# Initial state of a state-space layer: the lift of softplus split between ScalarE and GpSimd

**Profiler page.** One profiled execution on the slowest core, in us unless ns is written; L12 is line 12 of the kernel. 1 busy time (PEld: TensorE's weight loads), 2 busy tenths in 40 slices (PEclk: granted clock), 3 DMA queues, 4 the chain that ended last, 5 costly groups with the idle time before them and its releaser, 6 DMA issues.

```text
span 1484.3 us, 22901 instructions; the slowest of 8 cores (1451.8 to 1484.3 us)
## 1 busy us (share of the span) xinstructions
PE 1346.1 (91%) x8556; PEld 732.1 (49%) x8556; DVE 1235.5 (83%) x1242; ACT 1042.8 (70%) x1684; POOL 542.2 (37%) x486
## 2 busy tenths in 40 slices
PE   7879899999999999999989977899979888689997
PEld 3434334444443444433333325676556665567875
DVE  5678979999899999997786779998889989686754
ACT  3567858878778687785675857889888797772221
POOL 3220211202112021120120129887799888670000
PEclk9989999999999999998887888999999999899999
DMA  5301202111112010110000006333245466210101
GB/s 140 104 26 30 72 15 65 37 56 45 44 32 70 22 58 15 58 51 15 22 1 30 1 26 173 107 115 104 63 126 178 118 190 182 57 51 0 58 15 43
DMA packets 53934, 97.00 MB, mean 65 GB/s; under 512 B 6368, under 2 KB 10592, under 8 KB 53824
## 3 DMA queue, kind: packets, MB, share of 16 engines
q1 hardware_dynamic: 53824, 95.54, 21.6%
HBM read 91.26 MB, written 4.26 MB: 64 GB/s over the span
## 4 chain that ended last, share of the span: by engine, by line
PE 49%; DVE 24%; ACT 9%; issue 8%; POOL 8%; DMA 1%; SPq 0%; DVEq 0%; POOLq 0%; ACTq 0%
PE psum L2104 9%; PE psum L2118 9%; DVE pre_p L1641 8%; PE psum L2036 7%; POOL dbu L1039 6%; DVE h L1491 6%; PE psum L2241 4%; PE psum L2267 4%; DVE pre_x L1602 3%; PE psum L2061 3%; PE psum L2050 2%; PE psum L1970 2%; PE psum L2080 2%; ACT ch L1103 2%; PE psum L1976 2%
## 5 line engine op out<-in xcount | busy, mean ns | idle before, releaser
L1641 DVE TENSOR_TENSOR pre_p<-pre_p,psum 128x2048 f32<-128x2048 f32 x192 | 437.5, 2280 | 91.5 <-ACT pre_p L1267 89.0
L1267 ACT ACTIVATE pre_p<-psum 128x1024 f32<-128x1024 f32 x384 | 373.0, 1026 | 126.7 <-PE psum L2104 125.6
L1491 DVE TENSOR_TENSOR_SCAN h<-psum,carry,dbu 128x512 f32<-128x512 f32 x256 | 316.6, 1271 | 44.9 <-ACT psum L1090 28.0
L1039 POOL TENSOR_TENSOR dbu<-dtx,bb 128x1024 f32<-128x1024 f32 x128 | 303.8, 2374 | 1.9 <-DMA bb<-b_rows 1.5
L2104 PE MATMUL psum<-diag_a,pre_r 32*128 32x512 f32 x1536 | 262.0, 673 | 13.5 <-ACT pre_p L1267 13.5
L2118 PE MATMUL psum<-pre_p,pre_z 128*32 128x256 f32 x3072 | 203.0, 409 | 14.6 <-DVE pre_p L1641 14.6
L1970 PE MATMUL psum<-ident,h 128*128 128x128 f32 x1024 | 159.5, 285 | 58.7 <-ACT ch L1103 32.8
L1090 ACT ACTIVATE psum<-dt,aneg 128x512 f32<-128x512 f32 x256 | 181.1, 709 | 44.6 <-DVE h L1491 41.9
L1103 ACT ACTIVATE ch<-psum,ct 128x256 f32<-128x256 f32 x436 | 185.4, 487 | 33.5 <-PE psum L1970 33.2
L962 POOL TENSOR_TENSOR pre_e<-pre_e,pre_rounded 128x384 f32<-128x384 f32 x64 | 69.1, 1080 | 370.5 <-ACT pre_e L1259 370.4
L2036 PE MATMUL psum<-pre_xt,win 128*128 128x387 f32 x512 | 188.8, 513 | 14.1 <-DMA pre_xt<-x_pre 5.3
(11 more groups left out here) (140 smaller groups left out, 1601.8 us busy)
## 6 DMA issues: line engine op xcount, KB each, us to landing
bb<-b_rows SPq DMA_DIRECT2D x128, 256.0 KB, 3.9
win<-w_in SPq DMA_DIRECT2D x96, 256.0 KB, 2.7
piece<-w SPq DMA_DIRECT2D x8, 1024.0 KB, 6.6
raw<-w SPq DMA_DIRECT2D x8, 1024.0 KB, 8.2
pre_xt<-x_pre SPq DMA_DIRECT2D x7, 774.0 KB, 5.1
wout<-w_out SPq DMA_DIRECT2D x8, 256.0 KB, 5.5
xres<-x_tm SPq DMA_DIRECT2D x2, 1024.0 KB, 8.5
x<-xres SPq DMA_DIRECT2D x2, 1024.0 KB, 6.4
```

The lines of the kernel that those rows point to most:

```text
L1039: nc.gpsimd.tensor_tensor(dbu[:, u % 2, :, :], dtx[:, pair(q), :], bb[:, u % BB_RING:u % BB_RING + 1, :].to_broadcast([P, 2, TC]), ALU.mul ...
L1267: nc.scalar.activation(to, ARG_HALF[half], ACT.Exp).then_inc(exp_done, 1)
L1491: nc.vector.tensor_tensor_scan(h[:, H_SLOT[u], j, :], DA[j][:, :], dbu[:, u % 2, j, :], carry[:, c.par, n, i:i + 1], ALU.mult, ALU.add).th ...
L1641: nc.vector.tensor_tensor(weights, weights, dtx_t.unsqueeze(2).broadcast_to([P, 4, NS, ROWS]), ALU.mult)\
```

**Timings so far.**

| what | us |
|---|---|
| time, median of 3 runs | 1464.81 (1462.29 to 1466.17) |
| profiled execution, span of its slowest core (core 3) | 1484.3 |
| spans of the eight cores in it | 1451.8 to 1484.3 |
| VectorE busy in that span | 1235.5 (83%) |
| TensorE matmul busy | 1346.1 (91%) |
| ScalarE busy | 1042.8 (70%) |
| GpSimd busy | 542.2 (37%) |

**Reference program.**

```python
xz = einsum('bld,ed->ble', hidden_states, in_proj_w); x, z = split(xz)
x = silu(causal_conv(x, conv_w) + conv_b)                  # 4 taps
dt, Bm, Cm = split(einsum('bld,ed->ble', x, x_proj_w))      # 64, 16, 16
dt = softplus(einsum('blr,dr->bld', dt, dt_proj_w) + dt_proj_b)
A = -exp(A_log)
def step(h, inp):                                          # over 4,096 tokens
    dA_t, dBu_t, c_t = inp                                 # exp(dt*A), dt*B*x, C
    h = dA_t * h + dBu_t
    return h, einsum('bdn,bn->bd', h, c_t)
y = (ys + x * D) * silu(z)
x = layernorm(hidden_states + y @ out_proj_w.T)
x = layernorm(x + ffn(x))                                  # ternary weights
```

**Modification.** ScalarE's copy of v out of the PSUM bank, with the bias, becomes a relu. VectorE's max-and-add (line 1615) goes; GpSimd adds e to the relu in a new function, placed in GpSimd's program order at the step at which VectorE rounds. VectorE's sum now waits for that addition too; ScalarE's logarithm, which overwrites e, waited for the lift already.

```diff
+            def pre_lift(m, i):
+
+                b = m * NB + i
+                pool.wait_ge(pre_e_ready, b + 1)
+                pool.wait_ge(pre_read["dt"], b + 1)
+                nc.gpsimd.tensor_tensor(pre_dt(m, i), pre_dt(m, i), pre_e[:, b % E_RING, :], ALU.add).then_inc(pre_lifted, 1)
...
             for i in range(FIRST_DT + 1):
                 if i < FIRST_DT:
+                    pre_lift(0, i)
                     pre_excess(0, i)
                 if i:
                     pre_make_dtx(0, i - 1)
...
+                if s in ROUND_STEP:
+                    pre_lift(*ROUND_STEP[s])
                 if s in EXCESS_STEP:
                     pre_excess(*EXCESS_STEP[s])
...
-                nc.scalar.activation(pre_dt(m, i), bank, ACT.Identity, bias=bdt[:, i:i + 1]).then_inc(pre_read["dt"], 1)
+                nc.scalar.activation(pre_dt(m, i), bank, ACT.Relu, bias=bdt[:, i:i + 1]).then_inc(pre_read["dt"], 1)
...
-            def pre_round_lift(m, i):
+            def pre_round(m, i):
...
-                dve.wait_ge(pre_read["dt"], b + 1)
-                nc.vector.scalar_tensor_tensor(pre_dt(m, i), pre_dt(m, i), 0.0, pre_e[:, b % E_RING, :], ALU.max, ALU.add)\
-                    .then_inc(pre_lifted, 1)
...
             def pre_sum(m, i):
...
+                dve.wait_ge(pre_lifted, b + 1)
                 dve.wait_ge(pre_excess_ready, b + 1)
```

More of the change, by code:

```diff
@@ L1649, in _ @@
                 if i < FIRST_DT:
-                    pre_round_lift(0, i)
+                    pre_round(0, i)
                 if i and i - 1 < FIRST_DT:
@@ L1664, in _ @@
                 if s in ROUND_STEP:
-                    pre_round_lift(*ROUND_STEP[s])
+                    pre_round(*ROUND_STEP[s])
                 if s in SUM_STEP:
```

**Outcome.** Run time stayed within half a per cent, up by 0.22%.

The changed kernel takes 1467.99 us (median of 20 runs) against 1465.01 us for the kernel before (median of 20 runs beside it). The ratio is 1.0022, with a 95% interval of 1.0016 to 1.0028: slower by about 3 us, a small difference, but outside the noise. The prediction was 1458 us, with 1448 to 1468 as the range.

A forecast was written before the change was run, and what follows sets the result against it. TensorE and VectorE were taken as both nearly full up to about 650 us, TensorE alone bounding after. VectorE's saving of 10 us less 3 us of collisions with GpSimd gave -7, so 1458 us, range 1448 to 1468.

The forecast's parts named there:

- TensorE and VectorE are both nearly full, and the chain passes between them: Up to about 650 us: TensorE busy 96 to 97 us in each 100, VectorE 93 to 96, waits passing between them.
- After 650 us TensorE bounds alone: After about 650 us: TensorE at 98 against VectorE's 78, so what VectorE saves there is worth nothing.
- 12.9 us of the chain in the middle: From 180 to 640 us: 2.8% of 460 us was counted as VectorE's saving on the chain of waits.
- 10 of these 16 are won: Of 16 us saved on the chain, 10 us count, because TensorE takes over before all of it is won.
- 3.4 us are on the chain at the start: At the start: 4.8% of its 70 us was counted as VectorE's saving on the chain of waits.
- An addition on GpSimd takes about 1.0 us and the relu as long as the copy: 64 GpSimd additions take 64 us, off the path except for slowing VectorE; the relu costs what the copy cost.
- Collisions cost 3 us on the chain: Additions reaching past the weighing slow VectorE operations that read only SBUF: 3 us on the chain.
- The way to the other side: Collisions outweigh the 44 us saved, with a longer start: about 1470 us; chance of slower 0.12.
- the longer way through GpSimd before step 0: Ahead of step 0: a longer way through GpSimd, part of the slower case of about 1470 us, not sized separately.
- 51 us of collisions: If most additions fall beside convolution taps, sums or roundings, 64 cost VectorE up to 0.8 us each, against 44 saved.

**Why the prediction was wrong.**

The forecast was 1458 us, 7 us faster; measured were 1467.99 against 1465.01 us, slower by 0.22%. The main cause is that TensorE's work, and not VectorE's, sets the length of the stage, so the freed VectorE time won 1.7 us in its middle, and no more than 2.4 us with the lift taken off every engine. Against that, the additions on GpSimd cost about 1 us net at the start, and on the slowest cores of the profiled execution about 6 us more were spent at the end, where TensorE's clock was at its half for longer.

Here the lift is VectorE's max-and-add, which the change takes away; the additions are those that GpSimd makes in its place. The weighing is VectorE's multiplication of 128x2048, one in each of the stage's 192 steps; the middle of the stage is its steps 24 to 160, its start is what lies ahead of step 0, its end the steps 160 to 191.

- *TensorE and VectorE are both nearly full, and the chain passes between them.* Right as a reading, and misleading as a price. TensorE was busy 387 of 400 us both before and after. With the lift taken off every engine, the 136 steps in the middle of the stage still took 542.2 us on average, against 544.6 before, and the kernel took 0.9984 of its time (0.9966 to 1.0002).
- *After 650 us TensorE bounds alone, at 98 us in 100 against VectorE's 78.* Misread. The row is of a core whose clock was at 0.83 in that stretch. On core 0 of the same execution, at a clock of 1.00, it was 97 against 94, as in the stretches ahead of it:

```profile
650.00:750.00 100.00, 97.25 (x707) 39.61 (x699) 93.50 (x91) 77.32 (x104) 17.11 (x21) 1.00 0.06 17
```

  The sum took nothing from this stretch, so the figure of 1458 did not suffer from it.
- *12.9 us of the chain in the middle and 3.4 us at the start lie on the lift; 10 of these 16 are won.* This is the step that failed. The share that a line has on the chain of waits was here a loose upper bound, with a second engine full to within 3%: once the lift was gone, VectorE waited longer for the exponential (54.1 us from 125 to 740 us on core 2 of the changed kernel, 36.6 us on core 5 before), and TensorE's lines took over the chain. In the middle 1.7 us were won in place of 12.9 or of the larger part of it. When half of the input projection was left out, so that TensorE had room, the same move was worth 10.2 us; at equal time of TensorE's clock at its half it was 4.5 us. So the move is worth more where VectorE bounds, but even there the 10 us were not shown for the work alone.
- *3.4 us are on the chain at the start.* Also failed: the start became 1.0 us longer (32.9 to 33.9 us). Without any addition it took 31.7 us, so VectorE's saving was there, 1.2 us, and the additions cost 2.3. With the five first lifts put back on VectorE it took 33.0. Where it is lost shows in the order of time around the last two of them, VectorE and GpSimd of core 7 before and then of core 3 after, which began the part 0.2 us later (start, duration):

```profile
61.87 1.01 DVE L1630 TENSOR_TENSOR_SCAN pre_r<-ones_pair,pre_r 128x384 f32<-128x384 f32 x1
62.80 3.00 DVE L1602 SCALAR_TENSOR_TENSOR pre_x<-pre_xz,cw,pre_x 128x384 f32<-128x384 f32 x3
...
67.23 1.49 POOL L962 TENSOR_TENSOR pre_e<-pre_e,pre_rounded 128x384 f32<-128x384 f32 x1 [1.85 <-ACT pre_e L1259]
...
67.85 3.21 DVE L1602 SCALAR_TENSOR_TENSOR pre_x<-pre_xz,cw,pre_x 128x384 f32<-128x384 f32 x3
68.68 1.31 POOL L969 TENSOR_TENSOR pre_x<-pre_x,pre_r 128x384 f32<-128x384 f32 x1
...
70.98 0.35 DVE L1612 TENSOR_SCALAR pre_rounded<-pre_e 128x384 f32<-128x384 f32 x1
71.25 0.56 DVE L1615 SCALAR_TENSOR_TENSOR pre_r<-pre_r,pre_e 128x384 f32<-128x384 f32 x1
```

```profile
61.68 1.18 POOL L963 TENSOR_TENSOR pre_r<-pre_r,pre_e 128x384 f32<-128x384 f32 x1
62.06 1.62 DVE L1638 TENSOR_TENSOR_SCAN pre_r<-ones_pair,pre_r 128x384 f32<-128x384 f32 x1
...
63.60 3.77 DVE L1612 SCALAR_TENSOR_TENSOR pre_x<-pre_xz,cw,pre_x 128x384 f32<-128x384 f32 x3
...
68.28 1.55 POOL L969 TENSOR_TENSOR pre_e<-pre_e,pre_rounded 128x384 f32<-128x384 f32 x1 [1.32 <-ACT pre_e L1269]
68.96 3.81 DVE L1612 SCALAR_TENSOR_TENSOR pre_x<-pre_xz,cw,pre_x 128x384 f32<-128x384 f32 x3
69.79 1.30 POOL L976 TENSOR_TENSOR pre_x<-pre_x,pre_r 128x384 f32<-128x384 f32 x1
...
71.06 1.30 POOL L963 TENSOR_TENSOR pre_r<-pre_r,pre_e 128x384 f32<-128x384 f32 x1
72.69 0.35 DVE L1622 TENSOR_SCALAR pre_rounded<-pre_e 128x384 f32<-128x384 f32 x1
```

  Beside the additions VectorE's scan takes 1.62 us in place of 1.01, and the three taps of the convolution behind it 3.77 in place of 3.00: 1.4 us, of which the missing lift gives 0.47 back. In the next block GpSimd runs three operations almost back to back, and the taps take 3.81 us in place of 3.21, of which the missing lift again gives back 0.47. Together that is the 1.0 us. With no addition anywhere the scan in that place took 1.01 us and the three taps 3.04.
- *An addition on GpSimd takes about 1.0 us and the relu as long as the copy.* Right: the addition took 957 ns on average, and the relu 603 ns from 120 to 655 us against 604 for the copy.
- *Collisions cost 3 us on the chain.* Too low for the additions as a whole. In the 136 steps, with the lift's 33.1 us gone, VectorE's scan, sum and rounding became 3.3, 3.3 and 1.8 us longer in total on core 0. But the sum and the rounding took as long with the additions left out, so only the 3.3 us of the scan go with them, and on the chain little of that counts: leaving the additions out shortened those steps by only 0.7 us more. Over the whole kernel, leaving them out was worth 5.6 us against the changed kernel (0.9984 against 1.0022): 2.3 at the start, 0.7 in the middle, and the rest in parts where the clock differs from core to core, which was not traced further.
- *The way to the other side.* It named the longer way through GpSimd before step 0, which is real at 1.0 us, and 51 us of collisions, where VectorE's operations became 8.4 us longer. A part of the loss was in neither. From step 160 to 191 of the stage, the kernel before takes 112 to 114 us. The changed kernel takes 109.6 us on some cores and 118 on others of the same execution, with the same program; on the latter TensorE's clock is at its half for 24 to 27 us of the stretch, on the former for 6.8. With eight cores and the slowest as the metric, the 118 weighs most. With only the five first lifts moved, no core showed 118.

What stays open: why the clock falls there on one core and not on another. TensorE's lone wait of 5.1 us for ScalarE around its silu was put forward for it. But all eight cores of the changed kernel have that wait, those with 109.6 us and those with 118, and with the last chunk's eight lifts back on VectorE it was gone while five cores still showed 118 us. A core of the kernel with no addition on any engine took 117.8 us, and two of the kernel before with half of the projection 117.9, so it needs no addition on GpSimd. What the runs show is that the level goes with TensorE's clock. The Trainium skill, in "TensorE: Matmul & The Clock Gate" (Part 1, What's actually happening), says that how many matmuls at a kernel's start run at the slow clock varies from run to run, with the phase of the clock gate at that start. Whether the spread over the cores at the end of this stage has the same cause is not shown, as no run here sets the phase. The stretches come from one profiled execution of each kernel. Over 19 executions of the changed kernel and 25 of the kernel before, the mean core was 1.5 us longer (1460.2 against 1458.7) and the longest core 2.9 us (1465.9 against 1463.0), so the start and the wider spread of the cores fit the loss in kind; how often a core meets the 118 was not measured.

**What to carry to other kernels.**

Where two engines are full to within a few per cent, price a saving on one by how much shorter the stage can get before the other binds, not by the line's share of the chain of waits. The idle time of the fuller engine is only a first limit: with TensorE busy 97 us in 100, the 136 steps had 16 us to give, and leaving the lift out altogether gave 2.4. So leave the operation out before moving it: if the time hardly moves, no better place for it will help. When the metric is the slowest of eight cores, compare the cores stretch by stretch, since a stretch with several levels counts with its worst.

**What the runs showed of the hardware.**

- VectorE's scan of 128x384 took 1005 to 1019 ns in the kernel before, on core 0, and up to 1751 ns in the changed kernel, with 64 more GpSimd operations around. The sum, at 552 ns in the median, reached 1368 ns on core 0 in both kernels. The weighing, which reads one input from PSUM, stayed within 2253 to 2290 ns. The Trainium skill, in "GPSIMD Engine Reference" (1. Specifications), states that GpSimd shares its SBUF interfaces with VectorE and contends with VectorE instructions that have two SBUF inputs; for the sum, the taps and the weighing the trace agrees. The scan, one of whose inputs is a single broadcast column of SBUF, was slowed too.
- Short spells of TensorE's half clock (1.2 GHz) set the length of a stretch: 32 matmuls took 3.64 us for 1.93, and the 31 steps took 109.5, 112.1, 113.5 and 118.2 us with 6.8, 13.7, 17.1 and 27.3 us at the half clock in the two kernels. TensorE's busy time did not show it (22.8 of 25 us on either core); the clock column and the number of matmuls did.
- On two cores of the run with the last chunk's lifts on VectorE, the clock stood at 0.81 from 776 to 858 us, and they took 116.3 us for the same steps, less than the 117.7 of the cores that spent 27.3 us of them at the half clock. This level came to neighbouring cores in pairs (2 and 3, 4 and 5, or 6 and 7); in four of the five traces that have it, the other pair of the die shows none of it.
